# One background schedule over all scan tiles of a Mamba-like layer, with three buffers for the replicated operands

## The diff under test

One generator per engine now runs over all 1536 tiles, in one order: P, the fronts 2 to 5, the outputs 0 and 1, the fronts 6 and 7, the outputs 2 to 5. A stage starts when the slot of the one before it is over, or at a tile that PLAN gives (328 for front 4, 1170 for output 4). The slot of a front has 100 tiles instead of 92, that of an output 116 instead of 108, and the steps within are spaced wider (four groups of a front 12 tiles apart instead of 9, the down projection's groups 3.5 instead of 3), with some steps of ScalarE and VectorE parted in two. Nothing is emptied at a chunk's end; wb of a chunk's first tiles is made among the tiles before it. `dtr` and `dur` have three buffers, filled two positions ahead instead of one. `py` is moved out at the fourth tile after its block instead of the seventh, stored at the seventh instead of the ninth, and TensorE waits for each half of it by itself.

```diff
-    dtr = sbt("dtr", [128, 2 * TN])
-    dur = sbt("dur", [128, 2 * TN], BF16)
+    dtr = sbt("dtr", [128, 3 * TN])
+    dur = sbt("dur", [128, 3 * TN], BF16)
...
-    PLAN = [[("P", 0), ("F", 2), ("F", 3)],
-            [("O", 0), ("O", 1), ("F", 4), ("F", 5)],
-            [("O", 2), ("O", 3), ("F", 6), ("F", 7)],
-            [("O", 4), ("O", 5)]]
-    ORDER = ([("F", 0), ("F", 1)] + [x for p in PLAN for x in p]
+
+    PLAN = [(("P", 0), 8), (("F", 2), 0), (("F", 3), 0), (("F", 4), 328),
+            (("F", 5), 0), (("O", 0), 0), (("O", 1), 0), (("F", 6), 0),
+            (("F", 7), 0), (("O", 2), 0), (("O", 3), 0), (("O", 4), 1170),
+            (("O", 5), 0)]
+    ORDER = ([("F", 0), ("F", 1)] + [ph for ph, _ in PLAN]
              + [("O", 6), ("O", 7)])
     NPROD = {"F": 60, "O": 57, "P": 16}
     NLOAD = {"F": 28, "O": 40, "P": 0}
-    LEN = {"F": 92, "O": 108, "P": 44}
+    LEN = {"F": 100, "O": 116, "P": 44}
+    NT_ALL = NC * NJ
+    START, pos = {}, 0
+    for ph, at in PLAN:
+        START[ph] = max(pos, at)
+        pos = START[ph] + LEN[ph[0]]
+
+    def n_before(kind, ph):
+        return sum(x[0] == kind for x in ORDER[:ORDER.index(ph)])
     USES = {"F": [32 + o for o in range(28)],
             "O": ([o for o in range(8)] + [10 + 2 * o for o in range(16)]
                   + [41 + o for o in range(16)]), "P": []}
...
-        if u >= 4:
-            q.wait_ge(s["o_st0"], 64 * (u // 2 * 2 - 2))
-            q.wait_ge(s["o_st1"], 64 * (u // 2 * 2 - 2))
+        if n_before("O", ph):
+            q.wait_ge(s["o_st0"], 64 * n_before("O", ph))
+            q.wait_ge(s["o_st1"], 64 * n_before("O", ph))
...
-            yield 9 * i + 7
+            yield 12 * i + 9
...
-            yield DN + 3 * o - 3
+            yield DN + 7 * o // 2 - 3
...
     def q_rep(q, dd):
         c, d = dd // DH, dd % DH
-        if dd >= 2:
-            q.wait_ge(s["exp"], 6 * (dd - 1))
-            q.wait_ge(s["w"], 2 * (dd - 1))
-        q.dma_start(out=sl(dtr, (dd % 2) * TN, TN),
+        if d == 0:
+            dt_stored(q, 2 * c + 2)
+        if dd >= 3:
+            q.wait_ge(s["exp"], 6 * (dd - 2))
+            q.wait_ge(s["w"], 2 * (dd - 2))
+        q.dma_start(out=sl(dtr, (dd % 3) * TN, TN),
                     in_=AP(g_dt.tensor, (c * DH + d) * H * TN,
                            [[0, 8], [TN, 16], [1, TN]])
-                    ).then_inc(s["rdt%d" % (dd % 2)], 16)
-        q.dma_start(out=sl(dur, (dd % 2) * TN, TN),
+                    ).then_inc(s["rdt%d" % (dd % 3)], 16)
+        q.dma_start(out=sl(dur, (dd % 3) * TN, TN),
                     in_=AP(g_du.tensor, (c * DH + d) * H * TN,
                            [[0, 8], [TN, 16], [1, TN]])
-                    ).then_inc(s["rdu%d" % (dd % 2)], 16)
...
-        for c in range(NC):
-            dt_stored(q, 2 * c + 2)
-            q_rep(q, c * DH)
-            bg = chain(c, {"P": lambda u: q_prep(q),
-                           "F": lambda u: q_front(q, u),
-                           "O": lambda u: q_out(q, u)})
-            for j in range(NJ):
-                if j % NT == 0 and j // NT + 1 < DH:
-                    q_rep(q, c * DH + j // NT + 1)
-                if j % 48 == 8 and j > 8:
-                    q_ystore(q, c, j // 48 - 1)
-                advance(bg, j)
-            q_ystore(q, c, 7)
-            for _ in bg.gen:
-                pass
+        q_rep(q, 0)
+        q_rep(q, 1)
+        bg = chain({"P": lambda u: q_prep(q), "F": lambda u: q_front(q, u),
+                    "O": lambda u: q_out(q, u)})
+        for J in range(NT_ALL):
+            if J % NT == 0 and J // NT + 2 < NC * DH:
+                q_rep(q, J // NT + 2)
+            if J % 48 == 6 and J > 6:
+                q_ystore(q, J // 48 - 1)
+            advance(bg, J)
+        q_ystore(q, NC * 8 - 1)
         for u in range(6, 8):
...
-    def chain(c, make):
+    def chain(make):
         def run():
-            base = 8
-            for kind, u in PLAN[c]:
-                for due in make[kind](u):
-                    yield base + due
-                base += LEN[kind]
+            for ph, _ in PLAN:
+                for due in make[ph[0]](ph[1]):
+                    yield START[ph] + due
         return Stage(run())
 
     def advance(st, j, locked=True):
...
-        if first and J:
-            t.wait_ge(s["y_ev"], 2 * (J // 48))
         for hf in range(2):
+            if first and J:
+                t.wait_ge(s["y_ev"], 2 * (J // 48) - 1 + hf)
             i = t.matmul(out=sl(py, hf * 512, 512), lhsT=sl(sel, d8 * 128, 128),
...
             a.wait_ge(s["sp"], 3 * n + 1)
             a.activation(out=sa, in_=sa, func=AF.Exp, scale=-1.0
                          ).then_inc(s["sp"], 1)
+            yield 74 + k
             a.activation(out=sr, in_=bank(q), func=AF.Relu,
                          bias=col(C_DTB + i)
...
-            a.wait_ge(s["rdt%d" % (dd % 2)], 16 * (dd // 2 + 1))
+            a.wait_ge(s["rdt%d" % (dd % 3)], 16 * (dd // 3 + 1))
...
-        for c in range(NC):
-            bg = chain(c, {"P": lambda u: a_prep(a),
-                           "F": lambda u: a_front(a, u),
-                           "O": lambda u: a_out(a, u)})
-            for j in range(NJ):
-                a_exp(a, c, j)
-                if c % 2 == 0 and j >= 2:
-                    a_carry(a, c, j - 2)
-                if j % 48 == 6 and j > 6:
-                    a_yevac(a, c, j // 48 - 1)
-                advance(bg, j)
-            if c % 2 == 0:
-                a_carry(a, c, NJ - 2)
-                a_carry(a, c, NJ - 1)
-            a_yevac(a, c, 7)
-            for _ in bg.gen:
-                pass
+        bg = chain({"P": lambda u: a_prep(a), "F": lambda u: a_front(a, u),
+                    "O": lambda u: a_out(a, u)})
+        for J in range(NT_ALL):
+            a_exp(a, J)
+            if J >= 2 and ((J - 2) // NJ) % 2 == 0:
+                a_carry(a, J - 2)
+            if J % 48 == 3 and J > 3:
+                a_yevac(a, J // 48 - 1)
+            advance(bg, J)
+        a_yevac(a, NC * 8 - 1)
         for u in range(6, 8):
...
                                    ).then_inc(s["ev%d" % (q % 2)], 1)
+            yield MD + 5 * o // 2 + 5, False
             done(v, q)
             v.wait_ge(s["mm"], q + 2)
...
-            if c % 2 == 0 and j >= 3:
-                v.wait_ge(s["cy"], (c // 2) * NJ + j - 2)
+            c3, j3 = (J - 3) // NJ, (J - 3) % NJ
+            if c3 % 2 == 0:
+                v.wait_ge(s["cy"], (c3 // 2) * NJ + j3 + 1)
...
-        for c in range(NC):
-            front_done(v, 2 * c + 2)
-            if c % 2:
-                v.wait_ge(s["cy"], (c // 2 + 1) * NJ)
-            if c == 0:
-                v.wait_ge(s["e_bc"], 8)
-            bg = v_chain(c, {"P": lambda u: v_prep(v),
-                             "F": lambda u: v_front(v, u),
-                             "O": lambda u: v_out(v, u)})
-            v_w(v, c, 0)
-            for j in range(NJ):
-                v_advance(bg, min(j + 2, NJ - 1), j % 3 == 1)
-                if j % 3 == 1 and j // 3 + 1 < 128:
-                    v_w(v, c, j // 3 + 1)
-                v_scan(v, c, j)
-            for _ in bg.gen:
-                pass
+        v.wait_ge(s["e_bc"], 8)
+        bg = v_chain({"P": lambda u: v_prep(v), "F": lambda u: v_front(v, u),
+                      "O": lambda u: v_out(v, u)})
+        v_w(v, 0)
+        for J in range(NT_ALL):
+            v_advance(bg, min(J + 2, NT_ALL - 1), J % 3 == 1)
+            if J % 3 == 1 and J // 3 + 1 < NT_ALL // 3:
+                v_w(v, J // 3 + 1)
+            v_scan(v, J)
...
-            for j in range(NJ):
-                g_m(g, c, j)
...
+        for J in range(NT_ALL):
+            if J % NJ == 0:
+                front_done(g, 2 * (J // NJ) + 2)
+            g_m(g, J)
```

More of the change, by code:

```diff
@@ L304, in q_front @@
         for o in range(8):
-            yield 34 + o
+            yield 46 + o
             if o >= 2:
@@ L316, in q_front @@
         for o in range(8):
-            yield 48 + o
+            yield 58 + o
             if u == 0 and o == 0:
@@ L351, in q_out @@
         yield -8
[L352 removed]
+        uf = n_before("F", ph)
         q.wait_ge(s["mm"], Q0[ph])
@@ L418, in q_rep, with q_ystore @@
         c, d = dd // DH, dd % DH
-        if dd >= 2:
-            q.wait_ge(s["exp"], 6 * (dd - 1))
-            q.wait_ge(s["w"], 2 * (dd - 1))
-        q.dma_start(out=sl(dtr, (dd % 2) * TN, TN),
+        if d == 0:
[4 more added lines that the diff above has]
+        q.dma_start(out=sl(dtr, (dd % 3) * TN, TN),
                     in_=AP(g_dt.tensor, (c * DH + d) * H * TN,
                            [[0, 8], [TN, 16], [1, TN]])
-                    ).then_inc(s["rdt%d" % (dd % 2)], 16)
-        q.dma_start(out=sl(dur, (dd % 2) * TN, TN),
+                    ).then_inc(s["rdt%d" % (dd % 3)], 16)
+        q.dma_start(out=sl(dur, (dd % 3) * TN, TN),
                     in_=AP(g_du.tensor, (c * DH + d) * H * TN,
```

(125 more changed lines are left out.)

71 lines of the change are left out of this document (35 added, 36 removed), and 4 rows, old and new, of the table names.

## The program it belongs to

```python
xn = layernorm(x)
# layer on xn
u  = rmsnorm(xn) * norm1_w
uc = causal_depthwise_conv(u, dw_kernel, k=4) + dw_bias
uc = uc @ pw_w.T + pw_b
xh = uc.reshape(b, l, 16, 64)
xp = xh @ x_proj_w.T                      # dt_x (64), B (48), C (48)
dt = softplus(dt_x @ dt_proj_w.T + dt_proj_b)
A  = -exp(A_log)                          # 16 x 48
# for every time step, head, channel, state:
h  = exp(dt * A) * h + (dt * u) * B
y  = (h * C).sum(state)
x1 = xn + y @ out_proj_w.T + out_proj_b
h2 = rmsnorm(x1) * norm2_w
s  = x1 + (silu(h2 @ gate_w.T) * (h2 @ up_w.T)) @ down_w.T
# int8-like path on the same xn
g  = silu(quantize_rows(xn) @ quantize_rows(weight).T * scales + bias)
out = x + s * g
```

## The kernel as it stood

| what | value |
|---|---|
| median of three runs | 6033.63 us (5996.97 to 6055.44) |
| the profiled execution | 6039.98 us; span of its slowest core 6038.4 us |
| spans of the eight cores | 5981.5 to 6038.4 us |
| VectorE (DVE) busy | 4900.5 us, 81% |
| TensorE (PE) busy | 3410.6 us, 56% |
| GpSimd (POOL) busy | 3363.1 us, 56% |
| ScalarE (ACT) busy | 2837.7 us, 47% |
| first and last start of a wb multiply | 424.5 and 5660.9 us |

### Its profile

How to read it: one execution, slowest core, us unless ns; L and a number is a source line. 1 busy time by engine, 2 the same in 40 slices (tenths; PEclk the granted TensorE clock), 3 DMA queues, 4 the chain that set the end, 5 groups by cost and what they waited for, 6 DMA issues and landing times.

```text
span 6038.4 us, 52004 instructions; the slowest of 8 cores (5981.5 to 6038.4 us)
## 1 busy us (share of the span) xinstructions
PE 3410.6 (56%) x10704; PEld 1251.1 (21%) x10704; DVE 4900.5 (81%) x2906; ACT 2837.7 (47%) x4137; POOL 3363.1 (56%) x1604
## 2 busy tenths in 40 slices
PE   2563373643346667465666667465665757433599
PEld 1220121200012222122222222122222212100133
DVE  0129788799989999989869989989869989999623
ACT  3544566544443444556544444656643444434312
POOL 2116566577766566666646656666646666677400
PEclk9775685765567778576777677576777677555578
DMA  6653655531133444344444444444444344311244
GB/s 80 138 115 90 83 145 79 116 90 49 48 90 91 120 99 113 90 96 95 93 116 100 109 111 105 96 86 103 93 116 104 103 109 104 84 46 46 80 134 146
DMA packets 310387, 590.93 MB, mean 98 GB/s; under 512 B 60672, under 2 KB 118144, under 8 KB 309440
## 3 DMA queue, kind: packets, MB, share of 16 engines
q1 hardware_dynamic: 308800, 570.83, 40.0%
q0 software_dynamic: 1280, 16.78, 2.6%
HBM read 519.35 MB, written 101.73 MB: 103 GB/s over the span
## 4 chain that ended last, share of the span: by engine, by line
DVE 40%; issue 16%; PE 16%; DMA 12%; ACT 10%; POOL 3%; SPq 2%; DVEq 1%; ACTq 0%; POOLq 0%
DVE hb L1166 31%; DVE wb L1149 7%; ACT pa L947 5%; PE pg L638 3%; DMA dur<-g_du 3%; PE pg L565 3%; POOL mb L1269 2%; DMA wst<-g_op 2%; PE pg L608 2%; PE pg L651 2%; PE pg L591 2%; DMA kdb<-g_kd 2%; DMA g_xn<-fa 1%; PE py L674 1%; DMA g_du<-ba 1%
## 5 line engine op out<-in xcount | busy, mean ns | idle before, releaser
L1269 POOL TENSOR_TENSOR mb<-hb,bcl 128x1024 bf16<-128x1024 f32 x1536 | 3297.9, 2150 | 2196.4 <-DVE wb L1149 1651.4
L947 ACT ACTIVATE pa<-dtr,cols 128x1024 f32<-128x1024 f32 x1536 | 1714.2, 1116 | 2152.9 <-DVE hb L1166 2126.2
L674 PE MATMUL py<-mb,sel 128*128 128x512 bf16 x3072 | 1214.8, 514 | 1457.4 <-POOL mb L1269 1211.9
L1166 DVE TENSOR_TENSOR_SCAN hb<-pa,cy,wb 128x1024 f32<-128x1024 f32 x768 | 1755.7, 2330 | 70.3 <-ACT pa L947 69.6
L1166 DVE TENSOR_TENSOR_SCAN hb<-pa,wb 128x1024 f32<-128x1024 f32 x768 | 1708.6, 2269 | 102.6 <-ACT cy L953 100.4
L1149 DVE TENSOR_TENSOR wb<-dur,bcl 128x3072 bf16<-128x3072 bf16 x512 | 961.7, 1878 | 147.7 <-DMA dur<-g_du 147.6
L674 PEld LDWEIGHTS py<-mb,sel 128*128 128x128 bf16 x3072 | 293.1, 111 | 2306.4 <-issue 2257.2
L638 PE MATMUL pg<-ba,wst 128*128 128x512 bf16 x2048 | 615.9, 469 | 221.1 <-DVE fa L1094 212.6
L591 PE MATMUL pg<-ba,wst 128*128 128x512 bf16 x1280 | 362.7, 440 | 96.6 <-ACT fa L882 54.9
L638 PEld LDWEIGHTS pg<-ba,wst 128*128 128x128 bf16 x2048 | 231.1, 115 | 605.6 <-issue 538.6
L565 PE MATMUL pg<-fa,kdb 128*128 128x512 f32 x512 | 256.0, 651 | 138.0 <-DMA kdb<-g_kd 137.8
(11 more groups left out here) (101 smaller groups left out, 2549.3 us busy)
## 6 DMA issues: line engine op xcount, KB each, us to landing
dtr<-g_dt SPq DMA_DIRECT2D x256, 512.0 KB
dur<-g_du SPq DMA_DIRECT2D x256, 256.0 KB
wst<-g_gu SPq DMA_DIRECT2D x128, 512.0 KB, 9.1
wst<-g_dn SPq DMA_DIRECT2D x64, 512.0 KB, 5.6
wst<-g_bcw SPq DMA_DIRECT2D x96, 256.0 KB, 4.7
fa<-x SPq DMA_DIRECT2D x32, 512.0 KB, 8.9
g_xn<-fa SPq DMA_DIRECT2D x32, 512.0 KB, 15.3
kdb<-g_kd SPq DMA_DIRECT2D x64, 256.0 KB, 3.0
```

Of the source, the lines that this page charges most:

```text
L674: i = t.matmul(out=sl(py, hf * 512, 512), lhsT=sl(sel, d8 * 128, 128), rhs=sl(mb, (J % 4) * TN + hf * 512, 512), start=first, stop=last, s ...
L947: a.activation(out=sl(pa, (J % 2) * TN, TN), in_=sl(dtr, (dd % 2) * TN, TN), func=AF.Exp, scale=col(C_A + ti)).then_inc(s["exp"], 1)
L1166: v.tensor_tensor_scan(out=sl(hb, (J % 3) * TN, TN), data0=sl(pa, (J % 2) * TN, TN), data1=sl(wb, (g % 2) * 3072 + (j % 3) * TN, TN), init ...
L1269: g.tensor_tensor(out=sl(mb, (J % 4) * TN, TN), in0=sl(hb, (J % 3) * TN, TN), in1=sl(bcl, ((c % 2) * 12 + 6 + ti) * TN, TN), op=ALU.mult). ...
```

## Forecast, written ahead of the run

VectorE was taken to bound the scan, with only its 463 us of idle time to win (floor about 5570 us). Gains of 115, 75 and 40 us make 230, less 25 given back, from 6034 to 5830 us, range 5730 to 5940.

## Measured

Run time went down by 4.5%.

The changed kernel took 5756.98 us (median of 4 runs, 5752.13 to 5813.36) against 6029.63 us for the kernel before (4 runs); the ratio is 0.9548, 95% interval 0.9489 to 0.9607. The slowest of the four runs, 5813.36 us, was in the chip's slower state: the cores of one die show a lower granted clock there (0.69 to 0.70 against 0.74), and fast runs alone enter the ratio.

The account below looks back on a forecast made before the run.

Parts of the forecast that it names:

- VectorE sets the pace: In the scan, VectorE bounds the time; the change removes none of its work and can take only about 463 us idle.
- the floor at 5570 us: Lowest time thought possible for the whole kernel: 6034 us less VectorE's 463 us of idle time in the scan.
- The third buffer: At the wb multiplies, transfers issued twelve tiles ahead instead of six cut the 136.3 us wait for dur; 115 us off.
- The wider slots: In the scans, longer slots and split steps cut waits for ScalarE's carry copy (100.4 us) and exponential (70.1 us); 75 us off.
- 40 off the other waits: In the background steps, some 40 us goes from the front's sums (41.1 us of waits) and the other steps' waits.
- twice 41: Background steps other than the front's sums were said to wait about as much again twice over as those sums' 41.1 us.
- charged 25 us: Over the scan, 25 us given back because background stages now lie over stretches that were clear.
- the long chain: SyncE and ScalarE, strictly in order, let a late background stage delay replications and exponentials everywhere: 6150 us; chance 0.03 of slower by over 1%.
- Head, tail and y: Before the first scan and after the last, time stays the same; moving y out earlier gives next to nothing.

## Review

### Why the prediction was right in its time and wrong in its parts

**The main cause** of the 273 us is the one schedule over all scan tiles. With it alone, slots and buffers as before, the kernel took 5856.66 us against 6007.84, 151 us less. About half of that are the chunk boundaries: with chunks, VectorE stood idle for 82 us at the three of them together, of the 170 us by which the stretch of scans shrank in the traces; another 31 us of idle time went elsewhere in the stretch, and 57 us of VectorE's busy time. A boundary had two costs. Emptying the scan's own pipeline and filling it again is 15 to 19 us of idle time each time: the changed kernel with only this put back took 5797.67 us, 41 more than 5756.98, or 14 per boundary. Running the background steps that did not fit into the chunk, with no scan between them, left VectorE waiting between the steps for 17 and 18 us more at the last two. It mattered little which steps these were: with the chunks kept and the fronts placed ahead of the outputs the idle time at the boundaries was 84.5 us instead of 81.9, and the kernel took 5990.47 us against 6010.91, a ratio whose interval (0.9934 to 1.0001) just takes in no change. "Fronts first" gains little by itself. By the program's waits it is what lets the schedule run past a boundary, since a chunk's scan needs its fronts finished; the one schedule in the old order was not run.

**That VectorE sets the pace and only its idle time is to be had** held for the most part. Idle time in the scan stretch fell from 463 to 282 us. A further 69 us came from VectorE's own instructions, which the prediction had called fixed when it put the floor at 5570 us. A mean wb multiply, the one that makes (dt u) B for three tiles, took 1878 ns before and 1831 after with the same median (1778 and 1777), so some were stretched. How an instruction is stretched can be seen on another multiply. In the kernel before, on VectorE:

```profile
3021.53 0.73 DVE L1067 TENSOR_TENSOR fa<-fa 128x512 f32<-128x512 f32 x1
3022.36 2.43 DVE L1072 TENSOR_TENSOR ba<-fa 128x512 bf16<-128x512 f32 x1
```

and on GpSimd at that moment:

```profile
3015.07 9.17 POOL L1269 TENSOR_TENSOR mb<-hb,bcl 128x1024 bf16<-128x1024 f32 x4 [3.22 <-DVE wb L1149]
```

The multiply takes 0.69 us as a median. Here it starts while GpSimd is at work until 3024.24, and ends 0.55 us after that. The Trainium skill, page "SBUF — State Buffer", section "Who interferes with whom", says that a VectorE instruction with two SBUF inputs contends with a GpSimd instruction that reads SBUF, that the ports they share are an exclusive lock, and that the order of issue decides which of the two waits. This trace agrees: 2.43 us instead of 0.69. On the profiled cores 86 VectorE instructions took over 0.1 us more than the median of their kind before, 77 us more in all, against 53 with 29 us in the changed kernel and 50 with 26 us with the schedule alone. Every one of them started while a GpSimd instruction was running and ended 0.12 to 0.17 us less than its usual time after that one did. That is 48 of the 69 us; the other 21 were not traced. With the schedule alone VectorE was busy for 4844.9 us, so 56 of the 69 us came with the schedule; why fewer instructions met GpSimd there was not isolated.

**The third buffer was to give 115 us, the largest term, and gave 26.** This is the step that failed. The wait for dur did vanish (136.3 us before, none in the changed kernel's scan stretch), but a wait that ends last is not yet the one that costs. With three buffers alone the wait fell by 75 us as a median over the cores and the time by 26 (5981.86 us, ratio 0.9956, interval 0.9928 to 0.9984), while the waits for the carry copy and the exponential rose by 47 and that for the store of du by 6. With two buffers put back into the changed kernel it took 5783.46 us, 26 more (0.8% by the ratios to the kernel before), although 51.6 us of waits for dur returned; and with the one schedule and the short slots the third buffer took 31 us off (5856.66 to 5825.2). The reading that fits these numbers is that ScalarE was late too: without the wait for dur VectorE runs on to the scan and waits there for ScalarE. That it was late at the very same places was not traced one by one, and part of its lateness came with the buffer, as its own wait for the convolutions was 160.7 us before and 190.3 with three buffers alone. Of the 136.3 us 44.2 were also the three boundaries (15.0, 14.1 and 15.0), and belong to the first cause.

**The wider slots were to take 75 us off carry and exponential and 40 off the other waits.** They gave 68: with the short slots put back into the changed kernel it took 5825.2 us against 5756.98 (1.3% by the ratios to the kernel before). With two buffers and the one schedule they gave 73 (5856.66 to 5783.46). But they gave it elsewhere. Carry and exponential waited 205.1 us in the changed kernel, 181.6 with short slots, and 170.5 before: of the 75 us nothing came. What went were the background's own waits, 73.6 us in three groups (the reduction of a front, the sum of its dt, the second multiply of a gated pair), which the prediction had put at some 40 together with the rest. Its reading was low there: beside the front's 41.1 us, which it named, the other background steps waited 115 us before, not twice 41. Once steps are spaced out, their inputs are ready when VectorE comes to them.

**The boundaries were not given a term of their own.** The 150 us window that holds one, with 32 tiles instead of 54, was quoted, but its price was hidden in the terms for buffers and slots. The three gaps, read scan by scan, hold 83 us of idle time on the profiled core, which would have been a term at once. The one schedule was instead charged 25 us, for stages that now lie over stretches that were clear, and gave 151. So the sum of 205 us came near the measured time by luck, through errors that offset each other: 89 us too much for the buffers, some 47 too much for the slots, and 176 too little for the schedule. The three measured parts make 245 us, beside 251 against the same runs of the kernel before and 273 against the runs that the change was timed with.

**That the long chain would hold everything up**, the strongest way to a slower kernel, did not happen. The wait for the carry copy did rise from 100.4 to 147.5 us, but with the third buffer and not with the chain: it was 134.5 us with three buffers and the chunks kept, and 82.6 us with the one schedule alone.

**Head, tail and y** went as told: the first scan starts at 421.6 instead of 429.6 us, and from the last scan's start to the end it is 337.5 instead of 343.6 us. ScalarE's wait before moving y out was 22.4 us before and 28.8 after, so no gain is seen there; moving it alone was not tried.

### What to carry to other kernels

Read a loop's boundary from one core instruction to the next, in time, and price it by itself: neither a window nor a list of waits shows that 47 us pass from one scan to the next. Count in it only the time in which the engine stands idle, 34 of the 47 us here; the rest is work that moves elsewhere. If background work has to share a loop with a pipeline, let its schedule run through the boundaries, and order it by what the next chunk needs, so that nothing has to be emptied there. And before a buffer is added to remove a wait, look at what the other engines are doing during it: if a neighbour that takes its steps in order is late there as well, most of the wait only changes its name.

### What the runs showed of the hardware that was not expected

One of the longer waits for the carry that remain is seen to begin in a transfer. The timeline of the changed kernel in a front's convolution is shown for SyncE, then TensorE, ScalarE and VectorE (start us, duration us, instruction, idle before it):

```profile
3058.09 0.60 SPq L433 DMA_DIRECT2D dtr<-g_dt  x1
3058.74 0.60 SPq L437 DMA_DIRECT2D dur<-g_du  x1
3059.49 0.47 SPq L300 DMA_DIRECT2D g_xq<-ba  x1
3060.10 4.60 SPq L320 DMA_DIRECT2D kdb<-g_kd  x1
...
3072.09 5.95 PE L571 MATMUL pg<-fa,kdb 128*128 128x512 f32 x8 [14.03 <-DMA kdb<-g_kd]
...
3078.13 0.69 ACT L846 ACTIVATE ba<-pg,cols 128x512 bf16<-128x512 f32 x1 [13.90 <-PE pg L571]
...
3080.06 2.29 DVE L1168 TENSOR_TENSOR_SCAN hb<-pa,wb 128x1024 f32<-128x1024 f32 x1 [11.03 <-ACT cy L956]
```

The convolution's taps (256 KB) are issued 2 us behind a replication of 768 KB and a transposing store, and the issue itself took 4.60 us, where 0.32 is the median of the same instruction. TensorE starts on them 12 us after the issue began (the median landing is 3.0 us), ScalarE waits for TensorE, and VectorE for ScalarE's carry copy of 0.19 us. That the earlier transfers held this one up is read from their order here, and was not tested. Over the run TensorE waited 147.2 us for these taps, and 137.8 before. Whether they could be loaded earlier was not tried.
